# Head attention: VectorE's group work moved behind the masked outputs, and two groups projected beside each other

## What was changed

In VectorE's step, all the once-per-group work except the values now stands straight behind the masked outputs, ahead of the reduction of task 0 and of the division by the row sums. The values keep their place behind the division. Ahead of the loop, groups 0 and 1 are turned, and given their keys, in banks 0 and 1 and in banks 6 and 7; the two halves of the queries use the same two pairs in turn, and ScalarE moves them out in that order.

```diff
@@ VectorE, step of the loop
                             outputs(g - 1, (q - 1) % 4, 3)
-                        if front:
-                            maxima(g + 1, v, b, 0)
-                        if b > 0:
-                            scale(g, u, b - 1)
-                        elif not first:
-                            scale(g - 1, v, 3)
                         if b == 0 and front == 2 and g + 3 < NG:
                             norm(g + 3, v)
-                        if b == 1 and front == 2:
-                            values(g + 2, (q + 2) % 4)
                         if b == 1 and not first:
                             gate_logits(g - 1, v)
...
                         if b == 3 and g >= 2:
                             normed(g - 2, u)
+                        if front:
+                            maxima(g + 1, v, b, 0)
+                        if b > 0:
+                            scale(g, u, b - 1)
+                        elif not first:
+                            scale(g - 1, v, 3)
+                        if b == 1 and front == 2:
+                            values(g + 2, (q + 2) % 4)
                         if front:
                             maxima(g + 1, v, b, 1)
@@ ScalarE, ahead of the loop
                 for f in range(2):
-                    turned(f, f)
-                    keys(f, f)
-                    query(f, f, 0)
-                    query(f, f, 1)
+                    turned(f, f, 6 * f)
+                for f in range(2):
+                    keys(f, f, 6 * f)
+                for f in range(2):
+                    for half in range(2):
+                        query(f, f, half, 6 * half)
@@ TensorE, ahead of the loop
                 turn(0, 0)
+                turn(1, 1, 6)
                 keys(0, 0)
                 values(0, 0)
+                keys(1, 1, 6)
                 pe.wait_ge(S["k"], 1)
                 query(0, 0, 0)
+                pe.wait_ge(S["k"], 2)
+                query(0, 0, 1, 6)
+                pe.wait_ge(S["v"], 1)
+                values(1, 1)
                 pe.wait_ge(S["q"], 1)
-                query(0, 0, 1)
+                query(1, 1, 0)
                 pe.wait_ge(S["q"], 2)
-                turn(1, 1)
-                pe.wait_ge(S["v"], 1)
-                keys(1, 1)
-                values(1, 1)
-                pe.wait_ge(S["k"], 2)
-                query(1, 1, 0)
-                pe.wait_ge(S["q"], 3)
-                query(1, 1, 1)
+                query(1, 1, 1, 6)
```

```diff
-                def keys(f, q):
+                def keys(f, q, bank=0):
...
-                        m = pe.matmul(ps[r][:, 0:2 * T], w_k[rows, :], xt[rows, q % 2, :], start=True, stop=True)
+                        m = pe.matmul(ps[bank + r][:, 0:2 * T], w_k[rows, :], xt[rows, q % 2, :], start=True, stop=True)
```

More of the change, by code:

```diff
@@ L891, in _, with turned, query @@
             def _(act):
-                def turned(f, q):
+                def turned(f, q, bank=0):
                     act.wait_ge(S["ps_xt"], f + 1)
-                    act.activation(xt[:, q % 2, :], ps[0][:, 0:2 * T], ACT.Copy).then_inc(S["xt"], 1)
-                def keys(f, q):
+                    act.activation(xt[:, q % 2, :], ps[bank][:, 0:2 * T], ACT.Copy).then_inc(S["xt"], 1)
+                def keys(f, q, bank=0):
                     act.wait_ge(S["ps_k"], f + 1)
                     act.activation(K[:, q].rearrange("p (k r) t -> p r k t", r=2),
-                                   pair(0, slice(0, 2 * T)).rearrange("p r (k t) -> p r k t", k=2),
+                                   pair(bank, slice(0, 2 * T)).rearrange("p r (k t) -> p r k t", k=2),
                                    ACT.Identity, bias=b_k[:]).then_inc(S["k"], 1)
-                def query(f, q, half):
+                def query(f, q, half, bank=0):
                     act.wait_ge(S["ps_q"], 2 * f + half + 1)
@@ L906, in query @@
                         i = act.activation(Q[:, q].rearrange("p b (a e s) -> p e b a s", a=NBLK, e=NE)[:, e].rearrange("p (k r) a s -> p k r a s", r=2),
-                                           pair(0, slice(k * 2 * T, (k + 1) * 2 * T)).rearrange("p r (k a s) -> p k r a s", k=2, a=NBLK),
+                                           pair(bank, slice(k * 2 * T, (k + 1) * 2 * T)).rearrange("p r (k a s) -> p k r a s", k=2, a=NBLK),
                                            ACT.Identity, bias=b_q[:, e:e + 1])
@@ L967, in _, with turn, keys @@
             def _(pe):
-                def turn(f, q):
+                def turn(f, q, bank=0):
                     pe.wait_ge(S["xn"], f + 1)
                     for k in range(2):
-                        m = pe.transpose(ps[0][:, k * T:(k + 1) * T], xn[:, q % 2, 2 * k:2 * k + 2, :].rearrange("p b c -> p (b c)"), ident)
+                        m = pe.transpose(ps[bank][:, k * T:(k + 1) * T], xn[:, q % 2, 2 * k:2 * k + 2, :].rearrange("p b c -> p (b c)"), ident)
                     m.then_inc(S["ps_xt"], 1)
-                def keys(f, q):
+                def keys(f, q, bank=0):
                     pe.wait_ge(S["xt"], f + 1)
@@ L995, in query @@
                             rows = slice(r * H, (r + 1) * H)
-                            m = pe.matmul(ps[r][:, k * 2 * T:(k + 1) * 2 * T], w_q[rows, 2 * half + k, :], xt[rows, q % 2, :], start=True, stop=True)
+                            m = pe.matmul(ps[bank + r][:, k * 2 * T:(k + 1) * 2 * T], w_q[rows, 2 * half + k, :], xt[rows, q % 2, :], start=True, stop=True)
                     m.then_inc(S["ps_q"], 1)
```

## The program it belongs to

```python
sx = einsum('bsh,ndh->bnsd', x, hl_w) + hl_b            # x: layernorm of the stream; 4 heads of 16
pad = sx == 0
q = einsum('bnsd,neod->bneso', sx, wq)                   # 4 queries ("experts") per head
k = einsum('bnsd,nod->bnso', sx, wk)
v = einsum('bnsd,nod->bnso', sx, wv)
scores = einsum('bnesd,bntd->bnest', q, k) * d ** 0.5 + causal
att = softmax(scores, axis=-1)
qkv = where(pad[:, :, None], 0.0, einsum('bnest,bntd->bnesd', att, v))
out = transpose(qkv, (0, 1, 3, 2, 4)).reshape(b, nh, s, ne * d)
gs = softmax(einsum('bnsf,nef->bnse', out, gate_w) + gate_b, axis=-1)
mixed = einsum('bnsed,bnse->bnsd', out.reshape(b, nh, s, ne, d), gs)
hn = layernorm(mixed + resid, ln_g, ln_b)                # then the feed-forward
```

## The kernel as it stood

| | before |
|---|---|
| median of 3 runs | 1132.93 us (1129.7 to 1133.19) |
| profiled execution, its time | 1132.29 us |
| span of its trace | 1130.4 us |
| PE (TensorE) busy | 996.2 us, 88% |
| VectorE (DVE) busy | 820.6 us, 73% |
| ScalarE (ACT) busy | 528.9 us, 47% |
| GpSimd (POOL) busy | 266.0 us, 24% |
| chain that ended last | PE 40%, DVE 29%, issue 5% |

### One profiled run, no edit

One profiled execution on the slowest core, in us unless ns is written; L12 is line 12 of the kernel. 1 busy time (PEld: TensorE's weight loads), 2 busy tenths in 40 slices (PEclk: granted clock), 3 DMA queues, 4 the chain that ended last, 5 costly groups with the idle time before them and its releaser, 6 DMA issues.

```text
span 1130.4 us, 25338 instructions
## 1 busy us (share of the span) xinstructions
PE 996.2 (88%) x8958; PEld 638.8 (57%) x8958; DVE 820.6 (73%) x2654; ACT 528.9 (47%) x946; POOL 266.0 (24%) x340
## 2 busy tenths in 40 slices
PE   5998879986999999999999999999999999867885
PEld 4988869973455555555555555555555555434554
DVE  3899979993667777777777777777777776745775
ACT  0111134442455555555555555555555555435663
POOL 0111110001022232223222322232223322342443
PEclk9966689995899999999999999999999999989997
DMA  4433200000000000000000000000000000000112
GB/s 108 102 106 98 79 2 2 1 1 19 12 12 19 15 13 12 17 17 13 12 13 21 12 12 12 22 12 12 12 22 12 12 12 22 3 1 10 47 42 53
DMA packets 52583, 29.02 MB, mean 26 GB/s; under 512 B 41682, under 2 KB 44130, under 8 KB 52466
## 3 DMA queue, kind: packets, MB, share of 16 engines
q1 hardware_dynamic: 39922, 20.76, 7.3%
q10 hardware_dynamic: 12544, 6.71, 2.2%
HBM read 13.80 MB, written 4.19 MB: 16 GB/s over the span
## 4 chain that ended last, share of the span: by engine, by line
PE 40%; DVE 29%; issue 5%; POOL 2%; ACT 1%; SPq 0%; DMA 0%; POOLq 0%; DVEq 0%; ACTq 0%
PE bank L1041 12%; DVE c_nmax L774 12%; PE bank L1010 5%; DVE c_om L783 5%; PE bank L1022 4%; PE bank L996 4%; PE bank L1034 4%; DVE c_xn L485 3%; PE bank L978 2%; PE bank L986 2%; POOL c_qk L1206 2%; PE bank L1340 2%; PE bank L1011 2%; DVE c_oz L795 1%; DVE c_lg L800 1%
## 5 line engine op out<-in xcount | busy, mean ns | idle before, releaser
L774 DVE TENSOR_REDUCE c_nmax<-bank 128x4 f32<-128x512 f32 (+3 forms) x512 | 226.8, 485 | 197.6 <-PE bank L1011 197.4
L920 ACT ACTIVATE c_p<-bank 128x1024 f32<-128x1024 f32 x256 | 248.1, 1021 | 204.6 <-PE bank L1026 204.6
L714 POOL TENSOR_TENSOR c_oz<-c_oz,c_gs 128x256 f32<-128x256 f32 x128 | 78.3, 644 | 556.1 <-DVE c_gs L816 556.1
L1041 PE MATMUL bank<-w_sel,c_om 128*128 128x84 f32 x1024 | 143.9, 284 | 44.8 <-DVE c_om L783 44.8
L1041 PEld LDWEIGHTS bank<-w_sel,c_om 128*128 128x128 f32 x1024 | 124.2, 191 | 66.6 <-DVE c_om L783 65.5
L1010 PE MATMUL bank<-c_kbd,c_qk 128*128 128x512 bf16 (+3 forms) x512 | 142.6, 313 | 5.9 <-DVE c_nmax L774 2.0
L1022 PE MATMUL bank<-c_qk 32*128 32x512 f32 x1024 | 146.9, 643 | 0.4 <-DMA c_qk<-c_nmax_t 0.4
L1034 PE MATMUL bank<-c_p,c_v 128*32 128x512 f32 x1024 | 136.4, 604 | 3.0 <-ACT c_p L920 3.0
L906 ACT ACTIVATE c_qk<-bank,w_b_q 128x512 f32<-128x512 f32 x128 | 81.0, 684 | 60.1 <-PE bank L996 60.1
L1022 PEld LDWEIGHTS bank<-c_qk 32*128 32x128 f32 x1024 | 40.2, 183 | 107.2 <-issue 56.0
L1011 PE MATMUL bank<-w_tri,w_onehot 128*128 128x128 bf16 x512 | 97.9, 220 | 0.0
(11 more groups left out here) (176 smaller groups left out, 1555.4 us busy)
## 6 DMA issues: line engine op xcount, KB each, us to landing
c_kbd<-c_qk SPq DMA_DIRECT2D x128, 64.0 KB, 2.0
a_id_rows<-in_x SPq DMA_DIRECT2D x16, 256.0 KB, 3.3
a_id_rows<-in_x ACTq DMA_DIRECT2D x16, 256.0 KB, 3.4
c_qk<-c_nmax_t SPq DMA_DIRECT2D x256, 4.0 KB
out_h<-c_qk SPq DMA_DIRECT2D x16, 256.0 KB, 2.6
a_pe_rows<-in_table SPq DMA_DIRECT2D x64, 32.0 KB, 2.2
a_pe_rows<-in_table ACTq DMA_DIRECT2D x64, 32.0 KB, 2.1
cst<-in_consts SPq DMA_DIRECT2D x1, 642.0 KB, 4.6
```

The costliest lines, as they stand in the source:

```text
L774: i = dve.tensor_reduce(nmax[:, u, b // 2, :, b % 2, a], MB[(3 * b + j) % 2][:, at:at + NH * w] .rearrange("p (n w) -> p n w", n=NH), X, A ...
L920: act.activation(P[:, b % 2, 2 * h:2 * h + 2, :].rearrange("p n c -> p (n c)"), banks[:, 2 * h * 512:(2 * h + 2) * 512], ACT.Exp).then_inc ...
L1041: m = pe.matmul(ZB[:, e * Z_COLS:(e + 1) * Z_COLS], om[:, b % 2, e, :], sel[:, e, :], start=True, stop=True)
```

## Forecast, written ahead of the run

The prediction took TensorE to set the loop's pace, except where row-making products wait for VectorE's masked outputs. Its sum was 1132.9 - 43 (loop) - 4.5 (projections) = 1085 us, range 1075 to 1104 us.

## On the chip

The edit saved 5.1% of the run time.

The kernel after takes 1074.11 us (median of 4 runs, 1072.13 to 1075.55) against 1132.65 us before (median of 4 runs by then): ratio 0.9487, 95% interval 0.9464 to 0.951. That is 58.5 us less. The forecast had been 1085 us, 1075 to 1104, so the time lies just under the range.

The account below looks back on a forecast made before the run.

Parts of the forecast that it names:

- The main cause: In the head attention loop, row-making products wait for VectorE's masked outputs, 44.8 us; moving once-per-group work into VectorE's idle 1.49 us removes it.
- That nothing else would wait: In the loop, nothing else waits closely behind TensorE, so three steps per group (0.30, 0.54, 0.63 us) should run through.
- That rival: In the loop, moved work's own waits hold banks TensorE needs: 0.2 us in 120 steps, about 1155 us; chance of slower 0.03.
- The margin: In the loop, VectorE's cycle without the group work is about 4.5 us against TensorE's 5.1 us or more.
- The loop's term: In the head attention loop, nearly all of the 44.8 us wait for masked outputs is saved: 43 us.
- The projections' term: Ahead of the loop, two pairs of banks fill three 1.28 us gaps and one around the turn: about 4.5 us.

## Review

### Why the direction was right and the time too high

**The main cause, foreseen.** In the loop TensorE's row-making products (L1041, L1043 in the kernel after) waited for VectorE's masked outputs (`c_om`), because VectorE did the once-per-group work late in each step, after it had stood idle while the first maxima products were being made. Moved into that idle time, the work no longer holds TensorE up. With VectorE's order alone changed, the loop fell from 714.4 to 663.6 us and the whole kernel from 1133.17 to 1085.54 us; with the projections alone changed, the loop stayed at 714.3 us. This is 51 of the 59 us that the traces differ by.

**That nothing else would wait, right.** In the kernel before, the row-making products of the four steps of a group came 1.67, 1.90, 1.99 and 1.35 us behind the scores, afterwards 1.30, 1.29, 1.30 and 1.29 us. From the row-making products to the next scores it was 3.46, 4.27, 4.12 and 4.01 us in both. So a group went from 22.77 to 21.04 us. The feared waits of the moved work, on ScalarE's exponential and deviations, did not come: VectorE still idles 0.71 to 1.01 us ahead of the first reduction. That rival's price was also added up a little low: 120 steps of 0.2 us on top of 1132.9 us make about 1157 us, not 1155. The margin was counted as 4.5 us of VectorE's cycle against 5.1 us or more of TensorE's; without the wait TensorE's shortest step is 4.75 us, and VectorE kept up even there.

**The loop's term, mis-sized: 43 us forecast, 51 measured.** The forecast took the idle time of the products, 44.8 us, as the whole of the wait, and cut it a little. But idle time is counted from the end of the product ahead, and the profile's ends of products are modelled. In the kernel after, where nothing waits, the row-making products start 0.07 us before the last score product ends. So the first 0.07 us of every wait shows as no idle time. The step b = 3 shows it bare: its products had no idle time ahead of them, and yet they came 1.35 us behind the scores instead of 1.29. The row of the loads, in turn, shows too much. The masked outputs are the weights of these products, so their load waits too, and it had 65.5 us of waiting before and 1.7 us afterwards; but in each step it stands idle for 0.10 us even where nothing is late. Here that row from 312 to 1010 us, then the steps b = 2 and b = 3 from the timeline of the kernel before:

```profile
L1041 PEld LDWEIGHTS bank<-w_sel,c_om 128*128 128x128 f32 x994 | 120.6, 191 | 66.2 <-DVE c_om L783 65.5
```

```profile
616.41 1.14 PE L1022 MATMUL bank<-c_qk 32*128 32x512 f32 x8
...
618.40 0.97 PEld L1041 LDWEIGHTS bank<-w_sel,c_om 128*128 128x128 f32 x8 [0.80 <-DVE c_om L783]
618.40 1.12 PE L1041 MATMUL bank<-w_sel,c_om 128*128 128x84 f32 x8 [0.63 <-DVE c_om L783]
...
622.52 1.14 PE L1022 MATMUL bank<-c_qk 32*128 32x512 f32 x8
...
623.87 0.97 PEld L1041 LDWEIGHTS bank<-w_sel,c_om 128*128 128x128 f32 x8 [0.16 <-DVE c_om L783]
623.87 1.12 PE L1041 MATMUL bank<-w_sel,c_om 128*128 128x84 f32 x8
```

In b = 2 the products came 0.70 us late (1.99 against 1.29 us behind the scores): 0.07 us more than their own idle time, and 0.10 us less than that of the load. The distance from scores to row-making products, 6.91 us per group before and 5.18 after, holds the whole cost: 1.73 us per group, where the idle of the products says 1.47. With the gate logits alone moved the same came out again: 18.9 us less idle time, 21.1 us less in the loop. "TensorE: Matmul & The Clock Gate" of the Trainium skill, section "Step-by-step: what each phase is for", says that TensorE pulls a weight load ahead of running products when their row groups do not conflict or the load goes to the background weight buffer. The trace agrees as far as modelled ends can show it: in the kernel after, the load at 607.06 us starts while the last of the score products (606.73 us, 0.40 us long in all) still run.

**The projections' term, mis-sized: 4.5 us forecast, 11.2 measured.** Two pairs of banks do fill TensorE's waits for ScalarE, as forecast. But the forecast took the products ahead of the loop at the slow clock throughout, as the kernel before had them. The change of the clock was a term put at nothing. With the new order TensorE worked without gaps from 261 to 270 us, and the clock came to 2.4 GHz about 13 us behind the start of the layer norm instead of 39. A set of four query products took 1.13 us at the end instead of 2.08, and the stretch from the first maxima to the first row-making products 14.6 us instead of 16.8. What the clock alone is worth was measured with the new order in the loop and six spare products in the old projections' gaps, nothing overlapped: from the layer norm to the first row-making products it took 37.0 us instead of 42.0, in one trace of each. That is about 5 of the 11.2 us; about 6 are left for the overlap, somewhat more than the 4.5 counted. The division is rough, as the clock rose at another moment in each run: with the projections alone changed it rose about 15 us behind the layer norm and fell once more, and 8.8 us were won. The same page of the Trainium skill, section "What's actually happening", says that "the default state is throttled, and activity releases the throttle". The windows of the kernels before and after agree: 0.50 with TensorE busy for 1.63 of 3 us, and 0.82, then 1.00, behind windows with 3.00 of 3. Busy time alone does not tell it, though: with 13 spare products, all on one half of the array's rows, TensorE was busy for 12.00 of 12 us at 0.50, and the clock rose only about 25 us behind the start of the layer norm.

**What took the time out of the range.** The two terms were 8 and 7 us too small, and 3.4 us came back in stretches that the change doesn't touch (+2.3 and +1.1 us). That is within what these stretches scatter from trace to trace, so it is luck that the time lies only 0.9 us under the range. The forecast's bound of 1075 us left no room for both terms to be too small at once.

### What to carry to other kernels

- Where an engine idles in the middle of a step and is waited for at its end, put work that nobody waits for into the idle stretch. Compare the length of the idle time (1.49 us) with each piece (1.0 to 1.4 us), and check that the piece's own inputs are there by then.
- To price a late operand of TensorE, take the distance between the starts of two neighbouring products in steps with and without the wait, not the idle time of the products; here 1.73 us per group by the distance, and 1.47 by the idle time.
- Products ahead of a loop that leave TensorE gaps may cost twice: the gaps (about 6 us here), and the clock that stays at 1.2 GHz (about 5 us here). Count both before judging an overlap there.

### What the runs showed of the hardware that was not expected

- TensorE could be busy for 12.00 of 12 us and still be granted 0.50 of its clock throughout, with the 13 spare products on one half of the rows among its work; with six on both halves the clock rose about 17 us behind the start of the layer norm, though TensorE had short gaps (0.39 to 0.93 us). Busy time in the profile alone did not tell when the clock would rise. Which feature of the work makes the difference was not separated.
- The clock can fall again once it has risen: to 0.53 from 285 to 288 us in the run with six spare products, in which TensorE was busy for 1.86 of the 3 us before and never idle for more than 0.74 us at a time from 280 to 288 us. In the kernel after it stayed at 1.00 behind windows with 1.59, 1.83 and 1.93 of 3 us; what makes that difference is open.
- Four float32 products that all use the same half of the array's rows took about 3.6 us at the slow clock, while four that alternate between the halves took 2.08 us. Each product has two records; on one half they start 0.43 us apart one by one, on alternating halves two by two.
